# Weighting by values in two parts of 256 queries, one step apart, in an attention and experts kernel

**Profile.** How to read it: one execution, slowest core, us unless ns; L and a number is a source line. 1 busy time by engine, 2 the same in 40 slices (tenths; PEclk the granted TensorE clock), 3 DMA queues, 4 the chain that set the end, 5 groups by cost and what they waited for, 6 DMA issues and landing times. The chain is left out here.

```text
span 664.3 us, 10051 instructions; the slowest of 8 cores (650.2 to 664.3 us)
## 1 busy us (share of the span) xinstructions
PE 610.4 (92%) x3634; PEld 335.4 (50%) x3634; DVE 493.1 (74%) x665; ACT 384.2 (58%) x727; POOL 168.5 (25%) x208
## 2 busy tenths in 40 slices
PE   8997999999989999999999998899897898999994
PEld 4452333333323333333333332488776786888883
DVE  5568888877888988988978885368876869554444
ACT  3017887777777877878868878577531242222221
POOL 4994101121394430000000001222003523333220
PEclk9689999999999999999999999999897999999998
DMA  7545110000243321100000000291013122334321
GB/s 200 149 126 129 41 35 0 1 2 1 48 130 98 109 64 42 26 1 0 1 2 1 1 1 1 70 325 66 1 14 99 42 56 54 59 65 94 64 34 33
DMA packets 39753, 38.01 MB, mean 57 GB/s; under 512 B 24198, under 2 KB 28312, under 8 KB 39672
## 3 DMA queue, kind: packets, MB, share of 16 engines
q1 hardware_dynamic: 35544, 28.17, 18.2%
q0 software_dynamic: 4016, 9.19, 4.8%
q10 hardware_dynamic: 144, 0.00, 0.0%
HBM read 23.51 MB, written 1.11 MB: 37 GB/s over the span
## 5 line engine op out<-in xcount | busy, mean ns | idle before, releaser
L613 DVE TENSOR_REDUCE max_part<-p_pair 128x1 f32<-128x1024 f32 x256 | 305.4, 1221 | 57.9 <-PE p_pair L339 56.5
L590 ACT ACTIVATE prob<-p_score 128x512 f32<-128x512 f32 x512 | 270.8, 603 | 77.3 <-PE p_score L356 77.3
L339 PE MATMUL p_pair<-k_rows,q_rows 63*128 63x512 f32 x512 | 198.2, 467 | 18.4 <-ACT prob L590 5.2
L356 PE MATMUL p_score<-q_rows,k_rows 64*128 64x512 f32 x512 | 199.8, 464 | 2.8 <-ACT prob L590 2.8
L339 PEld LDWEIGHTS p_pair<-k_rows,q_rows 63*128 63x128 f32 x512 | 83.3, 187 | 192.1 <-ACT prob L590 143.1
L373 PE MATMUL p_av<-prob,v_ones 128*32 128x512 f32 x1024 | 136.4, 604 | 2.4 <-ACT prob L590 0.7
L356 PEld LDWEIGHTS p_score<-q_rows,k_rows 64*128 64x128 f32 x512 | 82.5, 184 | 12.8 <-ACT prob L590 12.5
L1387 DVE TENSOR_TENSOR act_lo<-gated,act_hi 128x512 fp32r<-128x512 f32 x52 | 48.3, 928 | 47.8 <-ACT act_hi L1276 47.6
L1291 ACT ACTIVATE gated<-p_unit 128x512 f32<-128x512 f32 x36 | 21.6, 599 | 106.2 <-PE p_unit L1086 83.8
L1668 POOL TENSOR_TENSOR gated<-gated,cw_all 128x512 f32<-128x512 f32 x32 | 43.9, 1376 | 112.6 <-ACT gated L1291 70.3
L1084 PE MATMUL p_unit<-h_feat,w_experts_high 128*128 128x512 f32 x144 | 58.2, 404 | 7.0 <-DVE gated L1379 7.0
(11 more groups left out here) (193 smaller groups left out, 704.2 us busy)
## 6 DMA issues: line engine op xcount, KB each, us to landing
cw_all<-cw_kept SPq DMA_DIRECT2D x32, 256.0 KB, 4.8
w_raw<-in_experts SPq DMA_DIRECT2D x17, 384.0 KB, 13.2
k_rows<-k_part SPq DMA_DIRECT2D x96, 64.0 KB, 2.1
q_rows<-y_feat POOLq DMA_DIRECT2D x96, 64.0 KB, 2.6
q_rows<-max_neg SPq DMA_DIRECT2D x128, 0.5 KB, 2.0
ff_raw<-in_ff POOLq DMA_DIRECT2D x8, 256.0 KB, 4.1
x_feat<-in_x_feat SPq DMA_DIRECT2D x4, 256.0 KB, 5.7
x_in<-in_x_own SPq DMA_DIRECT2D x2, 512.0 KB, 7.2
```

What stands on the lines that cost most here:

```text
L339: done = nc.tensor.matmul(banks[:, side, :], qs[row:row + MAX_ROW, h, q0:q0 + T], ks[row:row + MAX_ROW, h, kc * C:(kc + 1) * C], start=Tru ...
L356: nc.tensor.matmul(bank[:, :], ks[row:row + SIDE, h, key:key + T], qs[row:row + SIDE, h, c * C:(c + 1) * C], start=True, stop=True).then_i ...
L590: nc.scalar.activation(prob[k // QUAD % 2][:, k % QUAD, :], bank[:, :], ACT.Exp, scale=1.0 / DK ** 0.5).then_inc(act_read, 1)
L613: nc.vector.reduce_max(mpart[n % 2][:, t, kc:kc + 1], pair, AX.X).then_inc(dve_read, 1)
```

**Timings so far.**

| what | value |
|---|---|
| median time | 664.21 us (663.7 to 666.08) |
| the profiled execution's own time, its span | 666.08 us, 664.3 us (cores 650.2 to 664.3 us) |
| TensorE matmul busy (PE) | 610.4 us, 92% |
| VectorE busy (DVE), ScalarE busy (ACT) | 493.1 us, 74%; 384.2 us, 58% |
| from 200 to 440 us: PE, DVE, ACT busy of 240 us; granted clock | 225.49, 193.99, 185.84 us; 1.00 |
| weighting matmuls, line 373, x1024 (8 per four key tiles) | 136.4 us busy, 604 ns mean of one |
| their weight loads (PEld), x1024 | 20.8 us busy, 108 ns mean of one |
| maximum reductions, line 613, x256 | 305.4 us busy, 1221 ns mean of one |
| exponentials, line 590, x512 | 270.8 us busy, 603 ns mean of one; 77.3 us idle before them, released by line 356 |

**Reference program.**

```python
def mha(xin, wq, bq, wk, bk, wv, bv, wo, bo):      # x is (4, 2048, 256); a branch sees 128 features
    q = (xin @ wq.T + bq).reshape(b, s, H, DK)     # H = 8 heads, DK = 16
    k = (xin @ wk.T + bk).reshape(b, s, H, DK)
    v = (xin @ wv.T + bv).reshape(b, s, H, DK)
    scores = jnp.einsum('bshd,bthd->bhst', q, k) * (1.0 / np.sqrt(DK))
    a = jax.nn.softmax(scores, axis=-1)
    o = jnp.einsum('bhst,bthd->bshd', a, v).reshape(b, s, DH)
    return o @ wo.T + bo
...
x1 = layernorm(xh + mha(xh, ...), g1, be1)         # branch 1: the first half of the features
x2 = layernorm(xsh + mha(xsh, ...), g2, be2)       # branch 2: the same, smoothed along time
y = concatenate([x1, x2]); y = layernorm(y + relu(y @ w_ff1.T + b_ff1) @ w_ff2.T + b_ff2)
# then top-k routing, 16 experts and a shared one, and a last layernorm
```

**Patch.** Each weighting of four key tiles is issued as two parts: part 0 with queries 0 to 255 at its old place in the order, part 1 with queries 256 to 511 after the score of the next step. Waits stand ahead of part 0 only, and `summed` is signalled after part 1 only. The flag `start` is set in part 0 of a unit's first four tiles alone, `stop` in part 1 of its last four.

```diff
+PARTS = 2
...
-            def weigh(n, quad):
+            def weigh(n, quad, part):
 
                 branch, _, h = unit_of(n)
 
-                pe.wait_ge(act_read, ACT_AT["score", step_of(n, quad * QUAD + QUAD - 1)] + 1)
-                if quad == 0 and n:
+                if part == 0:
+
+                    pe.wait_ge(act_read, ACT_AT["score", step_of(n, quad * QUAD + QUAD - 1)] + 1)
+                if part == 0 and quad == 0 and n:
 
                     pe.wait_ge(o_raw_ready, n)
-                if quad == 0 and n % (OCH * H) == 0:
+                if part == 0 and quad == 0 and n % (OCH * H) == 0:
 
                     pe.wait_ge(dve_read, DVE_AT["v", branch, NT - V_TILES] + 1)
+                cols = slice(part * C // PARTS, (part + 1) * C // PARTS)
                 for j in range(QUAD):
                     half, tile = tile_of(quad * QUAD + j)
                     col = ((half * HALF_TILES + tile) * H + h) * VW
-                    last = nc.tensor.matmul(p_av[32 * j:32 * j + 2 * DK, :], va[branch][:, col:col + 2 * DK],
-                                            prob[quad % 2][:, j, :], start=(quad == 0), stop=(quad == QUADS - 1))
-                last.then_inc(summed, 1)
+                    last = nc.tensor.matmul(p_av[32 * j:32 * j + 2 * DK, cols], va[branch][:, col:col + 2 * DK],
+                                            prob[quad % 2][:, j, cols], start=(quad == 0 and part == 0),
+                                            stop=(quad == QUADS - 1 and part == PARTS - 1))
+                if part == PARTS - 1:
+                    last.then_inc(summed, 1)
...
-                before = step_of(n, k) - WEIGH_LAG
-                if before % QUAD == QUAD - 1 and before > 0:
-                    weigh(before // NT, before % NT // QUAD)
+                for part in range(PARTS):
+                    before = step_of(n, k) - WEIGH_LAG - part
+                    if before % QUAD == QUAD - 1 and before > 0:
+                        weigh(before // NT, before % NT // QUAD, part)
...
-            weigh(UNITS_A - 1, QUADS - 1)
+            for part in range(PARTS):
+                weigh(UNITS_A - 1, QUADS - 1, part)
```

**After the run.** New time over old: 1.0324, so slower.

The changed kernel takes 693.97 us (median of 4 runs, 684.21 to 704.12) against 665.14 us (663.7 to 669.45). In part of the runs of these kernels some cores get a lower granted clock and the run takes longer, as in two of these four (701.20 and 704.12 us, with the slowest core's clock at 0.950 and 0.931), so ratios are taken without such runs: 1.0324 here (95% interval 1.024 to 1.0408), which on 665.14 us gives 686.7 us, or +21.5 us. The other two runs took 684.21 and 686.74 us. The prediction was 672 us with a range of 653 to 688: slower, as forecast, but by more than twice the 8 us forecast. The 686.7 us lies just inside the range, the median of all four runs outside it.

A forecast was written before the change was run, and what follows sets the result against it. The prediction took the loop through the pair bank held open across part 1 as the limit: 2.69 against 2.62 us for 128 weightings, +9 us, with few steps paying added switching. It forecast 672 us, range 653 to 688.

The forecast's parts named there:

- ScalarE's wait: Around a weighting in the attention: scores arrive more evenly, so ScalarE's wait of about 0.3 us should go.
- each part would take 0.55 to 0.58 us: On TensorE, each weighting part takes 0.55 us including its weight load, or up to 0.58 us if switching costs more.
- the step between them pays for a switch: The score step between the two parts takes 0.43 rather than 0.30 us, because of a switch.
- the exposed load: At each weighting part on TensorE: a load of weights that is not hidden, 0.11 us per part.
- TensorE alone would need 2.43 us: TensorE's own work for four key tiles in the attention, parts and steps summed: 2.43 us.
- the pair bank would become the limit: One pair bank, held open across part 1 of the weighting, becomes the limit: 2.69 against 2.62 us.
- The loop's size, 2.69 us: Pair-bank loop per four key tiles: step 0.43, part 0.56, maximum to VectorE's start 0.43, reduction 1.22, release about 0.05 us.
- +0.07 us for each of 128 weightings is +9 us: Over the attention: 2.69 against 2.62 us, for 128 weightings, adds 9 us.
- steps with other TensorE work: Attention steps with other TensorE jobs: added switching of about 0.2 us counts in full, but these are few.
- The strongest way to the other side: Pair loop closes faster; TensorE or VectorE's two reductions set about 2.5 us, -15 us: 649 us; chance of faster 0.27.

**Why the direction was right and the size too small.**

In a step of the attention TensorE makes one maximum matmul and one score matmul. VectorE reduces the maxima of two steps together, as a pair that fills one bank of PSUM; there are two such banks.

The main cause of the measured +21.5 us: part 1 of the weighting stands between the two halves of a pair of maxima, so the pair's PSUM bank is held open 0.57 us longer, and TensorE, VectorE and that bank form a loop of 2.90 us for four key tiles, where the kernel before needed 2.62 us. TensorE waits 107 times, 37.0 us in all, for VectorE to release the bank (1.8 us before). With VectorE's reduction cut to half its columns and everything else left, the period falls to 2.48 us and the kernel takes 647.34 us; with the parts two steps apart, so that both stand between pairs, it is 2.47 us and 658.01 us; with the weighting unsplit but moved in between the two halves of a pair it is 3.34 us and 739.87 us.

- **That ScalarE's wait would go: right.** Before, the step ahead of a weighting stood idle for 0.19 us until ScalarE had read a score bank; in the changed kernel that wait is gone. Where no maxima are left, at the end of the attention, the change shortens the period from 2.60 to 2.30 us.
- **That each part would take 0.55 to 0.58 us, and that the step between them pays for a switch: right in size.** A part takes 0.57 us from its start to the next matmul's, two parts 1.14 against 0.99 us for one piece. The step between them takes 0.42 us where steps not next to a weighting take 0.23. What costs is standing apart, not the size: back to back the two parts take the same 1.07 us as the one piece, and the kernel 667.29 us (ratio 1.007). Whether a part's extra time is the exposed load, as the prediction had it, or the switch, no run separates. The Trainium skill, "TensorEngine Tiling (Array Packing)", section "Key Properties", says that a change of the tiling mode drains TensorE. The trace fits that: maxima and scores use row tiles (63 or 64 rows by 128 columns) and the weighting column tiles (128 by 32), and the step next to a weighting takes 0.33 to 0.42 us, not 0.23.
- **That TensorE alone would need 2.43 us: nearly right.** With VectorE's work halved TensorE waits for no maxima and the period is 2.48 us.
- **That the pair bank would become the limit, through a maximum's bank held across part 1: right as a mechanism.** Each term that is put between the halves comes back in the period: 1.00 us of unsplit weighting in place of the part's 0.57 us makes it 3.34 instead of 2.90 us.
- **The loop's size, 2.69 us, was the step that failed; it measured 2.90.** The loop was summed as first step 0.43, part 0.56, second maximum to VectorE's start 0.43, reduction 1.22 and release 0.05 us. Two of these terms were too small. From the start of the pair's second maximum to VectorE's start the prediction took 0.43 us, from a step that did not follow a weighting. Here that maximum follows part 1, and it measured 0.54 us. For VectorE's release it took 0.05 us, which no row showed; it measured 0.14. These two are +0.20 us of the 0.21 missed; the reduction gave 1.23 for 1.22, the part 0.57 for 0.56, and the first step 0.42 for 0.43 (the rows before give 0.44). So the period rose by 0.28 us instead of 0.07. That margin of 0.07 us was smaller than the error of either term; the direction held because both errors went the same way, which was luck.
- **That +0.07 us for each of 128 weightings is +9 us: the count was too high and the factor far too low.** On core 2 the stretch with weightings grew by 23.7 us. Of the 127 distances between weightings, 84 plain ones grew by 0.25 us on average, 21.4 us in all. The 8 other plain ones and the last 8, which are nearly without maxima, gave back 3.0 us together.
- **That steps with other TensorE work would pay about 0.2 us of added switching, and be few: right on average.** The 27 distances with such work grew by 0.19 us on average, 5.1 us in all, but single ones by -0.31 to +0.76 us.

The strongest way to the other side, the pair loop closing faster than summed with about 2.5 us a period, did not happen in this kernel. But it is what the kernel does once both parts stand between pairs: 2.47 us, and 0.8% less time than before (ratio 0.9924, 0.9868 to 0.998). VectorE's two reductions take 2.46 us of that, and TensorE's work alone 2.48 us in the run with VectorE's work halved, so there the two set nearly the same pace.

**What to carry to other kernels.**

When work is moved in the order of an engine, look at which buffers are open across its new place. A bank that two instructions fill is busy from the first of them until its reader is done, and everything put between the two lengthens that loop one for one, as soon as the loop is the limit (0.43 us more of weighting between the halves, 0.44 us more of period here). Sum the loop with rows in the same surroundings: behind a weighting VectorE started 0.54 us after the pair's second maximum, in mid-stream 0.43 us, and its release had a price of its own, 0.14 us.

**What was not expected of the hardware.**

- With the two parts back to back, sixteen float32 matmuls of 256 columns in four column groups, with 16 weight loads of 109 ns on average, take the same 1.07 us as 8 matmuls of 512 columns with 8 loads. The loads go on until 308.86 us, beside matmuls that run from 308.28 us:

```profile
308.27 0.59 PEld L377 LDWEIGHTS p_av<-prob,v_ones 128*32 128x32 f32 x16 [0.24 <-ACT prob L598]
308.28 1.07 PE L377 MATMUL p_av<-prob,v_ones 128*32 128x256 f32 x16
```

  All those loads span 128 rows and return to the four column groups that are at work, and still they are hidden. The Trainium skill, "TensorE: Matmul & The Clock Gate", section "The mechanism", says that a weight load is pulled ahead of matmuls in flight when its row group does not conflict or when it goes to the background weight buffer, and lists loads as overlapping only when the row group differs. This trace shows loads hidden with the same row group, which fits the background buffer and not the list.
- The end of VectorE's reduction to the start of the maximum that it releases takes 0.14 us by the rows (307.66 to 307.80). In all 107 such waits of the changed kernel on core 2, and in the 108 of the kernel with the unsplit weighting inside a pair, it is between 0.145 and 0.147 us.
